# Turning three of four units of the attention weights through HBM in 32x32 squares, and weighing the values one step later

## What was changed

Of each batch the first three units are turned in squares, of the last batch of a phase the first two; TensorE turns the rest, 9 units of a phase. `sq` has two buffers and `pt_sq` and `turns` have three, each of one unit, and every unit has a store and three or four fetches of its own. The values of all batches but the last of a phase are weighed five steps after the last unit's scores, and projected in two halves in the next two steps; within a step the projection now stands ahead of the weighing. VectorE copies the first half of the weighed values and ScalarE the second, the other way round from before. Some items move by a step or so.

```diff
-BY_SQUARES = 1
-BY_PE = UPB - BY_SQUARES
+HALVES = (0, 1)
+SQ_RING = 3
-EXP_LAG, T_LAG, PV_LAG, Y_LAG = 1, 3, 4, 5
+EXP_LAG, SQUARES_LAG = 1, 3
-CROSS_W_AT = ([-7] + 4 * [-6] + [-4] + 3 * [-3] + 3 * [-2] + 2 * [-1] + 2 * [1],
-              [2, 3, 4, 4, 5, 5, 6, 7, 8, 8, 9, 9, 10, 11, 12, 13])
+CROSS_W_AT = ([-7, -6, -6, -6, -4, -3, -3, -2, -2, -2, -2, -1, -1, -1, 0, 2],
+              [4, 5, 5, 5, 6, 6, 6, 7, 7, 9, 10, 10, 11, 13, 14, 14])
...
-                for s, count in enumerate((0, 0, 3, 1, 0, 1, 2, 1)):
+                for s, count in enumerate((0, 0, 2, 2, 0, 1, 2, 1)):
...
-                        late = 1 if n else half if b % 2 else 0
-                        self.put(base + n * UNITS + b * UPB + 1 + late, ("v", L, n, b, half))
+                        self.put(base + n * UNITS + b * UPB + 1 + 2 * half, ("v", L, n, b, half))
...
+def squared(b):
+    return UPB - 1 if b < B - 1 else UPB - 2
+
+def turn_step(n, b, q):
+    return n * UNITS + b * UPB + q + (SQUARES_LAG if q < squared(b) or b == B - 1 else SQUARES_LAG + 1)
+
+def weigh_step(n, b):
+    return n * UNITS + b * UPB + UPB - 1 + (5 if b < B - 1 else 4)
...
+def projected_at(S):
+    for steps_after, batches, halves in ((1, range(B - 1), HALVES[:1]), (2, range(B - 1), HALVES[1:]), (1, (B - 1,), HALVES)):
+        unit = last_unit(S, steps_after, batches)
+        if unit:
+            yield unit, halves
...
-        pt = sb("pt", [P, BY_PE, HG * P])
-        sq = sb("sq", [P, SQUARES, BY_SQUARES * HG, SQUARE])
-        pt_sq = sb("pt_sq", [P, SQUARES, BY_SQUARES * HG, SQUARE])
+        pt = sb("pt", [P, 2, HG * P])
+        sq = sb("sq", [P, 2, SQUARES, HG * SQUARE])
+        pt_sq = sb("pt_sq", [P, SQ_RING, SQUARES, HG * SQUARE])
...
-            def move_squares(L, n, b):
...
+            def store_squares(L, n, b, q, k):
+                squares, m = PHASES[n].squares, squares_no(k)
+                sp.wait_ge(squares_turned, m + 1)
+                if m >= SQ_RING:
+                    sp.wait_ge(moved[m % SQ_RING], moved_times(k) - 16 * squares_in(k))
+                sp.dma_start(turns[m % SQ_RING, :, 0:squares], sq[:, m % 2, 0:squares]).then_inc(stored[m % SQ_RING], 16)
+
+            def fetch_squares(L, n, b, q, k):
+                squares, j_rows, m = PHASES[n].squares, PHASES[n].J, squares_no(k)
+                sp.wait_ge(stored[m % SQ_RING], stored_times(k))
+                if k >= UPB:
+                    sp.wait_ge(pv, 2 * att_batch(L, n, b))
                 for j in range(squares):
...
-                if unit and unit[3] == BY_SQUARES - 1:
-                    move_squares(*unit[:3])
+                unit = turned_at(S, by_squares=True)
+                if unit:
+                    L, n, b, q, k = unit
+                    store_squares(*unit)
+                    if q:
+                        fetch_squares(L, n, b, q - 1, k - 1)
+                    if not by_squares(k + 1):
+                        fetch_squares(*unit)
...
-                unit = unit_at(S - T_LAG)
-                if unit and unit[3] >= BY_SQUARES:
+                unit = turned_at(S, by_squares=False)
+                if unit:
                     turn_probs(*unit)
...
+                    for unit, halves in projected:
+                        project(*unit, halves)
+                unit = weighed_at(S)
+                if unit:
+                    weigh_values(*unit)
...
-                    copy_weighed(act, nc.scalar.copy, att_batch(*unit[:3]), 0)
+                if unit:
+                    copy_weighed(act, nc.scalar.copy, att_batch(*unit[:3]), HALVES[1])
...
-                if q == 0 and ab:
-                    dve.wait_ge(stored, 16 * ab)
-                nc.vector.transpose(sq[:, 0:squares, HG * q:HG * (q + 1), :].rearrange("p j t c -> p t j c"),
+                if m >= 2:
+                    dve.wait_ge(stored[(m - 2) % SQ_RING], 16 * ((m - 2) // SQ_RING + 1))
+                nc.vector.transpose(sq[:, m % 2, 0:squares].rearrange("p j (t c) -> p t j c", c=SQUARE),
```

More of the change, by code:

```diff
@@ L41 @@
 CLOSING = LAYER_UNITS + FC
-FF_ROWS_AT = (UNITS + 23, CLOSING - 2, CLOSING + 1)
+FF_ROWS_AT = (UNITS + 24, CLOSING - 2, CLOSING + 1)
 FF_CHUNKS_AT = (tuple(LAYER_UNITS + ch for ch in range(FC)),
@@ L124, in __init__ @@
             cross = base + UNITS
-            self.rows(cross - 9, L, 1, 0)
+            self.rows(cross - 8, L, 1, 0)
             self.products(cross - 10, L, 1, 0)
@@ L150, in __init__ @@
             now = [it for it in its if it not in late]
-            count = 0 if S % PERIOD == CLOSING and S > 0 else 1
+            T = S % PERIOD
+            weighing = S > 0 and any(weigh_step(n, b) == T for n in range(2) for b in range(B))
+            count = 0 if T == CLOSING and S > 0 or weighing else 1
             self.first[S], self.rest[S], self.late[S] = now[:count], now[count:], late
@@ L196, in unit_at, with turned_at, last_unit, weighed_at @@
     return L, n, u // UPB, u % UPB, L * LAYER_UNITS + T
-def in_two_steps(n, b):
-    return n == 1 and b < B - 1
+def squared(b):
[4 more added lines that the diff above has]
+    return n * UNITS + b * UPB + UPB - 1 + (5 if b < B - 1 else 4)
+def turned_at(S, by_squares):
+    for lag in (SQUARES_LAG, SQUARES_LAG + 1):
+        unit = unit_at(S - lag)
+        if unit and (unit[3] < squared(unit[2])) == by_squares and turn_step(*unit[1:4]) == S - unit[0] * PERIOD:
+            return unit
+    return None
+def last_unit(S, steps_after, batches):
+    L, T = divmod(S, PERIOD)
+    for n in range(2):
+        for b in batches:
+            if 0 <= L < LAYERS and weigh_step(n, b) + steps_after == T:
+                return L, n, b, UPB - 1, L * LAYER_UNITS + (n * B + b + 1) * UPB - 1
+    return None
+def weighed_at(S):
+    return last_unit(S, 0, range(B))
+def projected_at(S):
[3 more added lines that the diff above has]
+            yield unit, halves
+def closed_at(S):
+    return last_unit(S, 2, range(B - 1)) or last_unit(S, 1, (B - 1,))
 def ff_batches_at(S, table):
@@ L330, in block_kernel @@
         scores, nmax_s, exps, recips, probs_normed = sem("scores"), sem("nmax_s"), sem("exps"), sem("recips"), sem("probs_normed")
-        turned, pt_s, squares_turned, stored, moved = sem("turned"), sem("pt_s"), sem("squares_turned"), sem("stored"), sem("moved")
+        turned, pt_s, squares_turned = sem("turned"), sem("pt_s"), sem("squares_turned")
+        stored, moved = ([sem(f"{what}{i}") for i in range(SQ_RING)] for what in ("stored", "moved"))
         pv, y_half = sem("pv"), sem("y_half")
@@ L352, in block_kernel, with by_squares, squares_no, squares_in @@
         HI_NO = {it: i for i, it in enumerate(it for it in no if it[0] in "pw")}
+        def by_squares(k):
+            return k % UPB < squared(k // UPB % B)
+        def squares_no(k):
+            return sum(by_squares(u) for u in range(k))
         def turned_by_pe(k):
-            return k // UPB * BY_PE + max(0, k % UPB + 1 - BY_SQUARES)
+            return sum(not by_squares(u) for u in range(k + 1))
         def wait_probs_free(engine, k):
-            if k % UPB < BY_SQUARES:
-                engine.wait_ge(squares_turned, k // UPB * BY_SQUARES + k % UPB + 1)
+            if by_squares(k):
+                engine.wait_ge(squares_turned, squares_no(k) + 1)
             else:
                 engine.wait_ge(turned, turned_by_pe(k))
-        def moved_by(ab):
-            return 16 * sum(PHASES[bb // B % 2].squares for bb in range(ab + 1))
+        def squares_in(k):
+            return PHASES[k // UNITS % 2].squares
+        def stored_times(k):
+            return 16 * (squares_no(k) // SQ_RING + 1)
+        def moved_times(k):
+            return 16 * sum(PHASES[u // UNITS % 2].squares for u in range(k + 1)
+                            if by_squares(u) and squares_no(u) % SQ_RING == squares_no(k) % SQ_RING)
         def ff_y_ps(b):
@@ L389, in copy_weighed @@
         def copy_weighed(engine, copy, ab, half):
-            engine.wait_ge(pv, 2 * ab + HALF_NO[half] + 1)
+            engine.wait_ge(pv, 2 * ab + HALVES.index(half) + 1)
             if ab:
-                engine.wait_ge(y_half, 2 * (ab - 1) + half + 1)
+                engine.wait_ge(y_half, 2 * (ab - 1) + HALVES.index(half) + 1)
             copy(ot[:, half, :, :], ot_ps[half][:].rearrange("p (c n) -> p c n", n=P)).then_inc(ot_s[half], 1)
-        HALF_NO = (0, 1)
         @block.sync
@@ L427, in _ @@
             load_wo(0, 1)
-            def move_squares(L, n, b):
[L430 to L438, removed]
+            def store_squares(L, n, b, q, k):
[9 more added lines that the diff above has]
+                    sp.wait_ge(pv, 2 * att_batch(L, n, b))
                 for j in range(squares):
-                    rows = min(SQUARE, (PHASES[n].J - j * SQUARE + 15) // 16 * 16)
-                    sp.dma_start(pt_sq[j * SQUARE:j * SQUARE + rows].rearrange("c i h x -> c i (h x)"),
```

(76 more changed lines are left out.)

## The program it belongs to

```python
x = cross_attention(layer_norm(x, ln1_g, ln1_b), layer_norm(x, ln1_g, ln1_b), Wq1, Wk1, Wv1, Wo1, bo1) + x
x = cross_attention(layer_norm(x, ln2_g, ln2_b), context, Wq2, Wk2, Wv2, Wo2, bo2) + x
hg = layer_norm(x, ln3_g, ln3_b) @ Wff1 + bff1
h, gate = (hg[..., :FF], hg[..., FF:])
x = h * jax.nn.gelu(gate, approximate=False) @ Wff2 + bff2 + x
# cross_attention: 16 heads of 64
sim = jnp.einsum('bhid,bhjd->bhij', q, k) * SCALE
attn = jax.nn.softmax(sim, axis=-1)
out = jnp.einsum('bhij,bhjd->bhid', attn, v)
```

## Baseline

| | before |
|---|---|
| device time, median of 3 runs (lowest to highest) | 436.98 us (434.26 to 492.27) |
| device time of the profiled execution | 434.61 us |
| its span, slowest of 8 cores (all cores) | 432.8 us (431.4 to 432.8) |
| granted TensorE clock | 0.999 to 1.000 of full speed on all cores |
| TensorE busy, matmuls | 420.8 us (97%) |
| ScalarE busy | 333.0 us (77%) |
| VectorE busy | 313.7 us (72%) |
| GpSimd busy | 171.1 us (40%) |
| DMA queue of the kernel, share of 16 engines | 19.7%, 25.30 MB |

### Its profile

One profiled execution on the slowest core, in us unless ns is written; L12 is line 12 of the kernel. 1 busy time (PEld: TensorE's weight loads), 2 busy tenths in 40 slices (PEclk: granted clock), 3 DMA queues, 4 the chain that ended last, 5 costly groups with the idle time before them and its releaser, 6 DMA issues.

```text
span 432.8 us, 10613 instructions; the slowest of 8 cores (431.4 to 432.8 us)
## 1 busy us (share of the span) xinstructions
PE 420.8 (97%) x3574; PEld 377.8 (87%) x3574; DVE 313.7 (72%) x780; ACT 333.0 (77%) x1343; POOL 171.1 (40%) x220
## 2 busy tenths in 40 slices
PE   7989999999999999999999999999999999999997
PEld 7878888888997998888988889898899898898897
DVE  2978777797767866865779876869776777676554
ACT  2787887888887888886367978788898788889722
POOL 2546553424232754531222546434433332635220
PEclk9999999999999999999999999999999999999999
DMA  7932011110410134110022111110131111111101
GB/s 194 243 116 63 32 27 48 50 52 29 142 46 17 41 95 144 39 53 17 0 86 87 48 51 51 48 48 28 27 97 51 35 35 37 35 52 50 35 3 48
DMA packets 24374, 25.98 MB, mean 60 GB/s; under 512 B 3648, under 2 KB 19520, under 8 KB 24320
## 3 DMA queue, kind: packets, MB, share of 16 engines
q1 hardware_dynamic: 24320, 25.30, 19.7%
HBM read 17.42 MB, written 7.86 MB: 58 GB/s over the span
## 4 chain that ended last, share of the span: by engine, by line
PE 86%; DVE 5%; DMA 3%; ACT 3%; issue 1%; SPq 1%; POOL 1%; DVEq 0%
PE ot_ps L716 14%; PE ot_ps L728 13%; PE it_ps L560 9%; PE tr_ps L695 9%; PE it_ps L562 8%; PE it_ps L561 8%; PE sc_ps L560 7%; PE sc_ps L561 6%; PE sc_ps L562 6%; PE tr_ps L743 2%; DMA x<-in_x 2%; PE ot_ps L743 2%; PE it_ps L618 1%; ACT probs L835 1%; PE it_ps L580 1%
## 5 line engine op out<-in xcount | busy, mean ns | idle before, releaser
L547 POOL TENSOR_TENSOR probs<-probs,rrec 128x308 f32<-128x308 f32 (+1 forms) x128 | 111.5, 871 | 193.6 <-DVE rrec L1001 193.3
L835 ACT ACTIVATE probs<-sc_ps,nmax 128x128 f32<-128x128 f32 (+1 forms) x512 | 170.8, 355 | 2.5 <-DVE nmax L977 2.1
L835 ACT ACTIVATION_READ_ACCUMULATOR probs<-sc_ps,nmax 128x1 f32 x512 | 109.4, 214 | 0.0
L886 DVE TENSOR_TENSOR w_lo<-it_ps,w_hi 128x312 fp32r<-128x312 f32 (+1 forms) x128 | 73.7, 583 | 34.0 <-ACT w_hi L809 32.6
L809 ACT CAST w_hi<-it_ps 128x312 fp32r<-128x312 f32 (+1 forms) x128 | 64.8, 510 | 29.4 <-PE it_ps L562 26.4
L977 DVE TENSOR_REDUCE nmax<-sc_ps 128x4 f32<-128x308 f32 (+1 forms) x128 | 73.3, 573 | 10.2 <-PE sc_ps L562 9.5
L846 ACT COPY pt<-tr_ps 128x512 f32<-128x512 f32 (+1 forms) x96 | 56.9, 593 | 18.3 <-PE tr_ps L695 17.3
L728 PE MATMUL ot_ps<-wo_sb,ot 128*128 128x128 f32 x512 | 64.7, 275 | 0.0
L728 PEld LDWEIGHTS ot_ps<-wo_sb,ot 128*128 128x128 f32 x512 | 60.8, 192 | 0.0
L695 PE MATMUL tr_ps<-ident,probs 128*128 128x128 f32 (+1 forms) x384 | 57.7, 272 | 0.0
L560 PE MATMUL sc_ps<-w_hi,xt_hi 128*128 128x312 f32 (+1 forms) x128 | 51.5, 402 | 2.3 <-ACT probs L835 2.3
(11 more groups left out here) (100 smaller groups left out, 772.7 us busy)
## 6 DMA issues: line engine op xcount, KB each, us to landing
pt_sq<-turns SPq DMA_DIRECT2D x96, 64.0 KB, 2.0
turns<-sq SPq DMA_DIRECT2D x16, 256.0 KB, 2.0
turns<-sq SPq DMA_DIRECT2D x16, 192.0 KB, 1.9
raw<-in_wqk SPq DMA_DIRECT2D x4, 512.0 KB, 5.8
wo_sb<-in_wo SPq DMA_DIRECT2D x4, 512.0 KB, 8.0
raw<-in_wqk SPq DMA_DIRECT2D x4, 448.0 KB, 8.8
hid<-in_wv SPq DMA_DIRECT2D x2, 512.0 KB, 6.8
raw<-in_w SPq DMA_DIRECT2D x2, 512.0 KB, 4.6
```

The source lines that it names most:

```text
L547: nc.gpsimd.tensor_tensor(pr, pr, rrec[:, k % PRING, :].unsqueeze(2).to_broadcast([P, HG, J]), ALU.mult).then_inc(probs_normed, 1)
L835: ins = nc.scalar.activation(probs[:, k % PRING, t, 0:ph.J], sc_ps[k % 2][:, t * ph.JP:t * ph.JP + ph.J], ACT.Exp, bias=nmax[:, k % PRING, ...
L886: nc.vector.tensor_tensor(w_lo[:, w_slot(g), cols], src[:, 0:ph.HI * ph.GJ], w_hi[:, w_slot(g), cols].bitcast(F32), ALU.subtract).then_inc ...
```

## Expected

The prediction took TensorE to bound the kernel in attention: 434.6 - 26.4 us of transposes = 408.2 us, plus 5 us for waits on VectorE, gave 413 us, with 405 to 424 us as the range.

## On the chip

New time over old: 1.041, so slower.

The changed kernel is slower. It takes 455.2 us (median of 4 runs) against 436.64 us of the kernel before; the ratio is 1.041 with a 95% interval of 1.031 to 1.052. Either median counts one run in a slower state; without them the medians are 454.5 and 436.3 us.

A forecast was written before the change was run, and what follows sets the result against it.

The forecast's parts named there:

- What bounds the kernel, and what is taken off TensorE: Attention stretches: TensorE, busy 39.80 and 39.03 of 40 us, sets the time; 60 units fewer at 0.44 us save 26.4 us.
- VectorE's 60 further turns: VectorE's queue in attention: 60 added turns of 0.62 us, 37 us, make TensorE wait here and there, put at 5 us.
- The 95% busy time forecast for VectorE's dense stretch: Dense attention stretch: VectorE, busy 31.71 of 40 us, gains some 3.7 us of work in about 37.4 us.
- The strongest rival named: VectorE's queue sets every step, its 37 us come in series: 445 us; slower by over 2% had chance 0.04.
- The transfers should not be on the path: Stores and fetches of squares: landing early enough for the weighing, no time added, though the DMA share may about double.
- three steps (about 3 us each): The time claimed between the last turn in squares and the weighing that needs it.
- 2.0 us for a store and 2.0 us for a fetch: Transfers of squares: a store and a fetch each land 2.0 us after issue.
- All other matmuls stay; they only move: TensorE's remaining matmuls under the new order: none added or removed, and no cost reckoned for moving them.

## Afterwards

### Why the prediction was wrong

The forecast was 413 us (405 to 424), faster; measured were 455.2 us.

**What bounds the kernel, and what is taken off TensorE: right.** TensorE was 97% busy, and 60 units of four transposes at 0.44 us were to give 26.4 us. With everything of the change but the stores and fetches of squares, the kernel took 421.4 us; with one unit per batch in squares in the same new order, 442.65 us. The relief is 21.2 us. The price was somewhat high: TensorE's busy time fell by 23.2 us between the two, 0.39 us for a unit.

**VectorE's 60 further turns were to cost 5 us: too high.** 26.4 - 21.2 = 5.2 us didn't arrive, which looks like a hit and is luck: 3.2 us of it are the price of the transposes, and only 2.1 us are added idle time of TensorE (17.9 to 20.0 us), which no run puts down to VectorE alone. The 95% busy time forecast for VectorE's dense stretch was 86% (34.44 of 40 us) without the transfers: the turns hold 37 us of instructions and added 25.6 us to its busy time, as its instructions overlap at their ends. The strongest rival named, VectorE's queue setting every step (445 us), is not what happened, though the measured time lies on its side.

**"The transfers should not be on the path": this step failed, and it is the main cause.** Leaving out the stores and fetches of squares, and the waits for them, takes the changed kernel from 455.2 to 421.4 us, 33.8 us (open by some 4.5 us, the spread of the changed kernel). Three things were wrong in the step:

- It gave the weighing "three steps (about 3 us each)" after the last turn. From the third unit's turn to its weighing there were 7.4 us in self attention but only 3.5 us in cross attention, where a whole batch takes 7.5 us and three steps 5.6 us. The 3 us for a step were the pace of self attention, and the turn itself comes some 2 us into them.
- It counted 2.0 us for a store and 2.0 us for a fetch and left out the row in which they stand. SyncE needs 0.43 us to issue a fetch and 0.34 us for a store, nine to twelve fetches and three stores a batch: 9 x 0.43 + 3 x 0.34 = 4.9 us of the 7.5 us of a cross batch. Fetches wait for the landing of their store, and everything behind them in SyncE's program waits too; the second unit's fetches stand behind the third unit's store. In the trace of the changed kernel a third unit took 7.5 us from turn to squares in place in cross attention, and one in self attention 8.4 us.
- It left out what standing costs besides the standing. TensorE idled 20.6 us more and, for the same matmuls, was busy 14.1 us more, as its granted clock fell from 1.000 to 0.970 of full speed on the mean, and to 0.83 between 160 and 200 us.

That the transfers cost it is shown; how the 33.8 us divide among the links is open. Half of the fetches gave back 14.6 us, half of the bytes 8.4 us. Loads of weights cut to 16 columns gave back 5.1 us and not waiting for the third unit 4.1 us, neither clear of noise. With half of the fetches as many matmuls were done between 80 and 160 us as without transfers, and the loss began with a store that stood behind two loads of weights and took 5.9 us to land. Two links were left as they were in every run with three units in squares: the order of stores and fetches in SyncE's program, and the wait of a batch's first fetches for the weighing of the batch before (15.6 us in 12 waits, 1.0 us in the kernel before), by which a late batch delays the next.

**The new order of steps: a term that was left out.** "All other matmuls stay; they only move" took the moves as free. With one unit in squares, as before the change, and all the rest of the change in place, the kernel took 442.65 us, 7.5 us more than the kernel before. That part has no proven mechanism: three waits that are new in that trace hold 7.0 us.

So the way from before to after is 435.1 + 7.5 (order) - 21.2 (fewer transposes, more turns) + 33.8 (transfers) = 455.2 us. It closes by construction, as each term is the difference of two neighbouring runs; what it shows is the size of each step.

### What to carry to other kernels

When work moves from a full engine to a way over several queues, hold the length of that way, issue by issue in the order of the issuing engine's program, against the time the fastest stage leaves it, not the mean one; a landing time of 2 us says little where twelve fetches of 0.43 us stand in a row behind waits. What is tied to one more turn in flight grows faster than in proportion: here one unit in squares cost no wait, two gave back some 7 us, three 34 us. And try the new order of steps once with the old amount of work: here the order, with the copies and buffers that came with it, cost 7.5 us, over a quarter of the 26.4 us to be won.

### What the runs showed of the hardware

- The issue of one fetch of 64 KB in 512-byte pieces took SyncE 0.43 us at the median (0.30 to 1.84 us), and 0.42 us with half of the bytes: time by the transfer, not by the byte.
- In the changed kernel a store of squares landed after 2.1 us and a fetch after 2.2 us at the median, and at the longest after 8.0 and 5.6 us; with the loads of weights cut to 16 columns the longest were 4.5 and 4.6 us.
- TensorE's clock fell from 2.4 to 1.2 GHz for some microseconds in stretches with short waits, of 2.9 us at the longest: the mean grant between 165 and 170 us of the changed kernel is 0.54 of full speed, after a stretch of 5 us in which TensorE was busy for 3.87 and the grant was 0.78. But between 80 and 120 us it was busy for 35.76 of 40 us and kept the full clock, so not every such wait lowers it, and the runs don't show which do. In the kernel with half of the fetches its matmuls waited for squares 9.3 us in 12 waits, and the clock was 0.83 over 40 us.

```profile
160.00:165.00 5.00, 3.87 (x36) 3.11 (x37) 2.65 (x7) 1.76 (x10) 3.76 (x5) 0.78 0.37 115
165.00:170.00 5.00, 5.00 (x23) 4.54 (x23) 2.18 (x6) 2.74 (x17) 0.70 (x1) 0.54 0.29 78
```
